# Field interactions on eight cores: the order in which one field's blocks and another's sums are prepared

## The diff under test

`X_HI` gives, beside pairs 5 to 10, another order of blocks: the fourth field's X11 beside 5, X21 and X12 beside 6, X22 beside 7; the second field's T1 beside 7, T2 beside 8, T3 beside 9, T4 beside 10. The low parts on GpSimd follow this order. The load of A[2], which takes the place of B[1] in the raw fields, is issued beside pairs 11 and 12 in place of 10 and 11. Beside pair 1 ScalarE splits the weights of pair 3 before its other work there; before, it did that between the two bias additions.

```diff
 X_HI = {0: [(B[1], X11), (B[1], X12), (B[1], X21), (B[1], X22)], 1: [(B[0], T1)],
         2: [(B[2], X11), (B[2], X21)], 3: [(B[2], X12), (B[2], X22), (B[0], T2)],
-        4: [(B[0], T3)], 5: [(B[0], T4), (B[1], T1)], 6: [(B[3], X11), (B[3], X21)],
-        7: [(B[3], X12), (B[1], T2)], 8: [(B[3], X22), (B[1], T4)], 9: [(B[1], T3)],
+        4: [(B[0], T3)], 5: [(B[0], T4), (B[3], X11)], 6: [(B[3], X21), (B[3], X12)],
+        7: [(B[3], X22), (B[1], T1)], 8: [(B[1], T2)], 9: [(B[1], T3)], 10: [(B[1], T4)],
...
-X_LOADS = {A[0]: (1, 2), A[1]: (6, 7), A[2]: (10, 11), A[3]: (14, 15), C[0]: (17, 18), C[1]: (21, 22),
+X_LOADS = {A[0]: (1, 2), A[1]: (6, 7), A[2]: (11, 12), A[3]: (14, 15), C[0]: (17, 18), C[1]: (21, 22),
...
                 else:
+                    if n == 1:
+                        make_w_hi(1 + HI_LEAD)
                     for field, m in blocks:
                         make_x_hi(field, m)
                     add_bias(*made.pop(0))
-                    if n + HI_LEAD < N:
+                    if 1 < n < N - HI_LEAD:
                         make_w_hi(n + HI_LEAD)
                     add_bias(*made.pop(0))
```

## The computation

```python
row_idx, col_idx = np.triu_indices(16, k=1)            # 120 pairs of 16 fields
p = emb_inputs[:, row_idx]                             # emb_inputs: 4096 x 16 x 256, fp32
q = emb_inputs[:, col_idx]
out = jnp.einsum('bpe,pef->bpf', p, weight) * q + bias # weight: 120 x 256 x 256
```

## Where the time went without the edit

| | |
|---|---|
| median of 3 runs | 335.62 us (two at 335.42 and 335.62) |
| the profiled execution's own time | 336.31 us |
| its span, slowest core (core 3) | 334.8 us |
| spans of cores 0 to 7 | 332.7, 334.2, 333.3, 334.8, 332.5, 334.2, 333.1, 331.9 us |
| busy, share of the span | TensorE 97%, ScalarE 64%, VectorE 61%, GpSimd 53% |
| DMA | 95.82 MB, mean 286 GB/s |
| window 57 to 72 us, cores 1, 3, 5, 6 | 50 or 51 matmuls, granted clock 0.89 |
| the same window, cores 0, 2, 4, 7 | 57 or 58 matmuls, granted clock 1.00 |
| TensorE's longest wait for GpSimd's `x_lo` | 2.0 us on core 0, 2.1 us on cores 2, 3, 4, 5 and 7 |
| core 3 from 72 to 200 us | TensorE busy 128.00 of 128 us |

### One profiled run, no edit

How to read it: one execution, slowest core, us unless ns; L and a number is a source line. 1 busy time by engine, 2 the same in 40 slices (tenths; PEclk the granted TensorE clock), 3 DMA queues, 4 the chain that set the end, 5 groups by cost and what they waited for, 6 DMA issues and landing times.

```text
span 334.8 us, 5333 instructions; the slowest of 8 cores (331.9 to 334.8 us)
## 1 busy us (share of the span) xinstructions
PE 325.2 (97%) x1417; PEld 264.3 (79%) x1417; DVE 203.1 (61%) x309; ACT 214.8 (64%) x264; POOL 176.2 (53%) x137
## 2 busy tenths in 40 slices
PE   7898999799999999999999999999999999999995
PEld 3677788588888888888888888888888888888885
DVE  2598578548576675856859565444555544555543
ACT  3369677656748576576666876466576766764544
POOL 0068798945464644655455744337347673865200
PEclk9999999899999999999999999999999999999999
DMA  7999998979799999999999979796896987744545
GB/s 162 311 345 323 346 289 298 327 212 343 267 320 313 316 331 246 325 354 291 325 278 344 358 284 327 208 369 281 235 351 221 329 311 252 253 202 196 200 200 207
DMA packets 27388, 95.82 MB, mean 286 GB/s; under 512 B 3168, under 2 KB 3808, under 8 KB 27360
## 3 DMA queue, kind: packets, MB, share of 16 engines
q1 hardware_dynamic: 26928, 95.17, 85.3%
q10 hardware_dynamic: 432, 0.33, 0.6%
HBM read 32.57 MB, written 62.91 MB: 285 GB/s over the span
## 4 chain that ended last, share of the span: by engine, by line
PE 91%; DMA 2%; issue 2%; ACT 2%; DVE 2%; POOL 0%; SPq 0%; DVEq 0%; ACTq 0%; POOLq 0%
PE xw L592 91%; DMA x_raw<-x_first 2%; DVE result L482 1%; ACT result L746 1%; ACT x_hi L712 1%; DVE x_lo L421 0%; POOL x_lo L549 0%; ACT w_hi L722 0%; SPq L368 0%; DVE x_raw L440 0%; SPq L370 0%; DVE result L537 0%; POOL w_lo L543 0%; DVEq L470 0%; DVEq L479 0%
## 5 line engine op out<-in xcount | busy, mean ns | idle before, releaser
L482 DVE TENSOR_TENSOR result<-xw,x_raw 128x512 f32<-128x512 f32 (+1 forms) x227 | 152.7, 684 | 100.8 <-PE xw L592 97.5
L592 PE MATMUL xw<-x_hi,w_lo 128*128 128x512 f32 (+1 forms) x465 | 181.6, 391 | 4.1 <-POOL x_lo L549 2.1
L746 ACT ACTIVATE result<-result,bias_sb 128x1024 f32<-128x1024 f32 (+1 forms) x122 | 137.0, 1133 | 73.9 <-DVE result L482 56.6
L592 PE MATMUL xw<-x_lo,w_hi 128*128 128x512 f32 (+1 forms) x465 | 181.0, 389 | 0.0
L592 PE MATMUL xw<-x_hi,w_hi 128*128 128x512 f32 (+1 forms) x465 | 180.8, 389 | 0.0
L543 POOL TENSOR_TENSOR w_lo<-w_raw,w_hi 128x512 fp32r<-128x512 f32 (+1 forms) x58 | 88.8, 1531 | 122.3 <-ACT w_hi L722 122.2
L592 PEld LDWEIGHTS xw<-x_hi,w_lo 128*128 128x128 f32 x465 | 87.6, 188 | 25.1 <-issue 7.4
L592 PEld LDWEIGHTS xw<-x_hi,w_hi 128*128 128x128 f32 x465 | 87.7, 189 | 18.1
L592 PEld LDWEIGHTS xw<-x_lo,w_hi 128*128 128x128 f32 x465 | 87.7, 189 | 17.7
L549 POOL TENSOR_TENSOR x_lo<-x_raw,x_hi 128x512 fp32r<-128x512 f32 x45 | 58.5, 1318 | 0.0
L722 ACT ACTIVATE w_hi<-w_raw 128x512 fp32r<-128x512 f32 (+1 forms) x58 | 40.7, 702 | 10.3 <-DVE w_raw L452 10.1
(11 more groups left out here) (20 smaller groups left out, 18.8 us busy)
## 6 DMA issues: line engine op xcount, KB each, us to landing
out<-result SPq DMA_DIRECT2D x119, 512.0 KB, 6.1
x_raw<-x SPq DMA_DIRECT2D x30, 512.0 KB, 8.6
w_raw<-weight SPq DMA_DIRECT2D x29, 512.0 KB, 6.9
x_raw<-x_first SPq DMA_DIRECT2D x4, 256.0 KB, 6.3
w_raw<-w_first ACTq DMA_DIRECT2D x2, 128.0 KB, 5.0
w_raw<-w_second SPq DMA_DIRECT2D x1, 256.0 KB, 7.8
out<-result SPq DMA_DIRECT2D x1, 256.0 KB, 2.4
out<-result SPq DMA_DIRECT2D x1, 128.0 KB, 2.4
```

Source lines behind the costliest of these rows:

```text
L482: nc.vector.tensor_tensor(result_block(n, what), bank(n, what), x_raw[:, X_SLOT[head], min(what, 3), columns(n, what)], ALU.mult).then_inc ...
L592: done = nc.tensor.matmul(to, w[:, slot, w_at], xs[:, at, cols], start=start and t == 0, stop=stop and t == 2, skip_group_check=onto)
L746: nc.scalar.activation(place, place, ACT_IDENTITY, bias=bias_sb[:, n, half:half + 1]).then_inc(biased, 1)
```

## Forecast, written ahead of the run

TensorE, busy 97% of the span, was taken as the bound; losing the 2.2 us hole and 1.6 us of slow steps, the slowest core would gain about 3.6 us. Forecast 332.0 us, between 331.0 and 333.8.

## Timing with the edit

Run time went down by 1.1%.

The changed kernel takes 331.75 us (median of 3 runs, 331.70 to 331.81) against 335.62 us. The ratio is 0.9888, 95% interval 0.9859 to 0.9916: 1.1% faster. The profiled execution took 331.81 us against 336.31 us. In some executions, of either kernel, two or more cores ran at a granted clock of 0.81 for a long stretch (some 160 us in the profiles) and the time was over 350 us; the ratios leave these out, and their profiles are read on the other, undisturbed cores, or before the clock fell.

What follows compares the result with a forecast made beforehand.

Steps and rivals of the forecast that it cites:

- The hole closes and takes the half clock behind it along: Pair 9: TensorE's 2.2 us hole goes, plus 1.6 us of slow steps on four cores; core 3 from 334.8 to 331.0.
- The block would be ready near 56.5 us, four microseconds ahead: Beside pair 7, GpSimd makes the fourth field's last low part first, ready near 56.5 us, four microseconds before its use.
- The margins of pair 10's and 11's weights are a microsecond each and hold: Pair 10's weights ready at 61.2 us against use near 62.5 us; pair 11's near 66 against 67.
- The way to the other side that was feared: Small margins or the following field's later load make a new equal hole and clock fall: 336.5 us; no separate chance given.
- The earlier split of pair 3's weights frees ScalarE and GpSimd where TensorE doesn't wait for them: Pair 3's weights: splitting them earlier frees two engines that TensorE isn't waiting for there, so no gain.
- The slowest core gains 3.6 us: Whole kernel: the slowest core gains about 3.6 us by losing the pair 9 hole and the slow steps.
- The sum took core 2 to lose only the pair-9 hole: Core 2, at full clock, has only the pair 9 hole to lose: from 333.3 to 331.1 us.

## Review

### Why the prediction was right, and where one step of it was not

The prediction was 332.0 us, 331.0 to 333.8; measured 331.75. The main cause of the gain is one GpSimd operation in a fixed order: the low part of the fourth field's last block (X22) was made behind pair 10's weights, and in pair 9 TensorE stood still for it for 2.2 us. The change makes it ahead of them, and the hole is gone on all eight cores.

- *The hole closes and takes the half clock behind it along, 2.2 + 1.6 us on core 3.* Right. In the window from 57 to 72 us core 3 went from 50 matmuls at clock 0.89 to 66 at 1.00, 3.6 us of work. With the new order alone, and nothing done about pair 3's weights, an undisturbed execution took 331.81 us, as the whole change does. Exchanging only that block with one of the second field's, so that it came ahead of pair 10's weights, gave the same 66 matmuls and undisturbed cores of 328.5 to 330.4 us, against 330.7 to 334.1 us for the kernel before on the same chip; putting it one operation later than before made the hole 3.3 to 3.4 us.
- *The block would be ready near 56.5 us, four microseconds ahead.* The margin was right: on core 3 the block was ready at 54.8 us and TensorE came to it at 58.83 us. Both were 1.6 us earlier than in the profile of before. So was the second half of the second field, which that core loads near the start: it landed at 15.64 us, against 17.21 us before.
- *The margins of pair 10's and 11's weights are a microsecond each and hold.* They held. The weights were ready at 59.64 and 64.46 us on core 3, and TensorE began with them at 60.87 and 65.33 us, 1.2 and 0.9 us later. The way to the other side that was feared, a new hole from these margins or from the later load of the next field, didn't come: from 72 to 200 us TensorE on core 3 of the changed kernel is busy 128.00 of 128 us. A short stop of 0.28 us in pair 10, for ScalarE, was in no term of the sum.
- *The earlier split of pair 3's weights frees ScalarE and GpSimd where TensorE doesn't wait for them.* The outcome, no gain, stood: with that edit alone the ratio to the kernel before was 1.000 (0.9973 to 1.0026). The reason given was wrong. TensorE did wait there, 0.4 to 1.6 us near 25 us on four of eight cores, though the trace names VectorE. With the split put one bias addition later than before, the hole was on all eight cores, up to 2.4 us, and ended 0.36 us after GpSimd's low part of pair 3's weights, as it had in the kernel before.
- *Why closing that hole brought nothing that was measured.* The weights of pair 6 are ready 23.6 to 24.2 us after the second half of the second field has landed in the kernel before, and 23.0 to 24.0 us with the edit alone: the edit hardly moves them. Core 3 had the landing at 17.21 us and the weights at 41.02 us before, 15.64 and 39.41 us after the whole change. Before, TensorE began pair 6 at 41.28 us, just when these weights were there. What is saved at 25 us on a core with late loads is waited out again at 40 us: with the edit alone 1.13 and 1.17 us on the two cores whose landing came latest (16.26 and 16.32 us). This is argued from the traces: no run took that second wait away, and a gain of up to 0.27% from the edit isn't excluded.
- *The slowest core gains 3.6 us.* In the profiled executions it gained 4.5 us (334.8 to 330.3), in the medians 3.87. That the total came within 0.3 us of the sum is in part luck, as the first loads move single cores by more than that. The sum took core 2 to lose only the pair-9 hole and end at 331.1 us; it ended at 329.2. Beyond the hole its wait of 1.61 us near 25 us was gone as well. That can't be laid to the earlier split alone. The second half of the second field landed at 15.41 us on this core, 1.46 us earlier than in the profile of before; with the old landing of 16.87 us and its own distance of 23.2 us, or that of before, 23.8 us, pair 6's weights would have been ready at 40.1 to 40.7 us (an estimate), and TensorE came to them at 40.92 us before; so 0.6 us or less of the 1.61 would have been won. The change doesn't touch the order of the loads up to there, so this part is argued to be a difference of two executions; it wasn't tested.

### What to carry to other kernels

Where each engine has a fixed order, list for every part when it is made and in which step it is first read, and look for a part with a near reader behind one with a far reader. Exchanging two entries of such a list costs no work; here one such exchange alone brought the cores to the spans of the whole change, which is 1.1% faster. A short stop of TensorE can cost more than its length: here a stop of 2.2 us cost up to 3.8 us, as on some cores the clock fell to half soon after it. Before a second, smaller wait is taken on, look whether the next part of the same chain will be ready in time: if it isn't, the wait may only move.

### What the runs showed of the hardware that was not expected

- The same wait is followed by a slow stretch on some cores and not on others. After the hole of 2.0 to 2.1 us, four of eight cores of the kernel before fell to half clock for a while (window mean 0.89, 50 or 51 matmuls) and four did not (57 or 58). With the edit for pair 3's weights alone it was 5 of 8 cores in one profile and 2 of 8 in another, and in all three profiles the slowest undisturbed core was one that fell: such a stop should be priced with the fall of the clock. The fall doesn't come at once. On core 3 of the kernel before TensorE went on at 62.64 us, and its steps were 0.23 us until 64.09 us:

```profile
63.63 0.39 PE L592 MATMUL xw<-x_lo,w_hi 128*128 128x512 f32 x1
63.85 0.44 PE L592 MATMUL xw<-x_hi,w_hi 128*128 128x512 f32 x1
64.09 0.63 PE L592 MATMUL xw<-x_hi,w_lo 128*128 128x512 f32 x1
64.52 0.63 PE L592 MATMUL xw<-x_lo,w_hi 128*128 128x512 f32 x1
```

- A wait's name can be wrong by one operation that ended within 0.1 us of the right one. What told them apart was the constant lag, 0.36 us from the end of GpSimd's low part of pair 3's weights to the start of the matmul, on five cores of the kernel before and on all eight with the split put later. The Trainium skill's "Perfetto Trace Analysis" (section "Per-instruction lifecycle: what the profiler-reported window actually captures") puts the reported start of a matmul at its prefetch of data, which comes after all its semaphores are satisfied; by that the start follows the last of several arrivals and doesn't say which it was. The trace agrees: on core 3 of the kernel before the matmul starts at 26.06 us, behind GpSimd's end at 25.70 and VectorE's at 25.76.
- The half of the second field that VectorE and ScalarE wait for first landed, by the operation that it released, between 13.9 and 17.2 us on the cores of these profiles, with the same loads in the same order. That is a difference of over 3 us between cores and executions, more than several of the effects argued over here.
